# Graph attention on one core: who weighs the gathered rows, and where the small steps of the softmax run

### What is the reference?

```python
q = (feats @ Wq.T + bq).reshape(bs, NHEAD, HDIM).transpose(1, 0, 2)   # k, v alike
qe, ke, ve = q[:, c, :], k[:, r, :], v[:, r, :]       # edges are sorted by c
sim = jnp.einsum('hed,hed->eh', qe, ke) * scale
m = jax.ops.segment_max(sim, c, num_segments=bs)
p = jnp.exp(sim - m[c])
s = jax.ops.segment_sum(p, c, num_segments=bs)
out_e = (p / s[c]).T[..., None] * ve
agg = jax.ops.segment_sum(out_e, c, num_segments=bs)
return agg @ Wo.T + bo
```

### What does the change do?

The breaks of the segments (`nf`) come in one broadcast transfer per window, not eight, into a ring of three. The ring of weighted rows (`pv`) holds twelve tiles, not eight. Per window VectorE weighs 5 tiles in three instructions (it weighed 4 in two), GpSimd 1 (it weighed 2), ScalarE 10 as before. Three small steps leave VectorE: the subtraction of the maxima becomes a second matmul with a negated identity that TensorE accumulates (in place of a transpose of the difference), and the carry copy and the factor of the old sums move to ScalarE.

```diff
-            nf = sb(stack, "nf", [P, 2, P + 1])
+            nf = sb(stack, "nf", [P, 3, P + 1])
...
-            dd = sb(stack, "dd", [P, P])
+            minus = sb(stack, "minus", [P, P])
...
-            pv = sb(stack, "pv", [P, 8, NH * 33])
+            pv = sb(stack, "pv", [P, NV, NH * 33])     # NV = 12
...
             def shares(Q):
 
-                return ((0, 1), (2, 3), ()) if Q % 2 == 0 else ((), (0, 1, 2), (3,))
+                return (((0, 1), (2, 3), ()), ((), (0, 1, 2), (3,)), ((0, 1), (2, 3), ()), ((0,), (1, 2, 3), ()))[Q % 4]
...
-                        if w >= 2:
-                            e.wait_ge(S("l_bw2"), w - 1)
-                        for h in range(NH):
-                            e.dma_start(nf[h * W2:(h + 1) * W2, w % 2, :], breaks[w * W2:(w + 1) * W2, :]).then_inc(
-                                nfs.sem(w * NH + h), 16)
+                        if w >= 3:
+                            e.wait_ge(S("l_bw2"), w - 2)
+                        e.dma_start(nf[:, w % 3, :], breaks[w * W2:(w + 1) * W2, :].rearrange(
+                            "(a j) f -> a j f", a=1).to_broadcast([NH, W2, P + 1])).then_inc(nfs.sem(w), 16)
...
-                        if Q >= 2:
-                            e.wait_ge(S("l_summed"), 2 * Q - 2)
+                        if Q >= 3:
+                            e.wait_ge(S("l_summed"), 2 * Q - 4)
...
                 def back(v):
                     if 0 <= v < NW2:
-                        e.wait_ge(S("l_dd"), v + 1)
-                        e.transpose(psum[5][:, 2 * P:3 * P], dd[:, :], ident[:, :]).then_inc(S("l_td"), 1)
+                        if v == 0:
+                            e.wait_ge(S("l_begun"), 4)
+                        e.wait_ge(S("l_bw2"), v + 1)
+                        e.matmul(psum[5][:, 2 * P:3 * P], lhsT=ident[:, :],
+                                 rhs=sims[:, v % 2, :, :].rearrange("p h j -> p (h j)"), start=True, stop=False)
+                        e.matmul(psum[5][:, 2 * P:3 * P], lhsT=sc2[:, 1, :], rhs=minus[:, :], start=False,
+                                 stop=True).then_inc(S("l_td"), 1)
...
+                        e.wait_ge(S("l_run"), 2 * v + 1)
+                        e.copy(ts.rearrange("a (h k) -> a h k", h=NH)[:, :, 0],
+                               runs[:, 0, :].rearrange("a (h k) -> a h k", h=NH)[:, :, W2]).then_inc(S("l_carry"), 1)
...
                         e.activation(al[:, :], x0[:, 1, :], ACT.Exp, scale=SCALE).then_inc(S("l_al"), 1)
+                        e.wait_ge(S("l_al"), v + 1)
+                        if v:
+                            e.wait_ge(S("l_factor"), v)
+                        e.activation(x0[:, 2, :], al[:, :], ACT.Identity, bias=other[0:1, v:v + 1],
+                                     scale=head[0:1, v:v + 1]).then_inc(S("l_fa"), 1)
...
-                        e.tensor_copy(ts.rearrange("a (h k) -> a h k", h=NH)[:, :, 0], left[:, :, W2]).then_inc(
-                            S("l_carry"), 1)
...
-                        e.tensor_tensor(dd[:, :], z, sc2[:, 1, :], ALU.subtract).then_inc(S("l_dd"), 1)
-                        e.wait_ge(S("l_al"), v + 1)
-                        if v:
-                            e.wait_ge(S("l_factor"), v)
-                        e.tensor_scalar(x0[:, 2, :], al[:, :], -1.0, head[0:1, v:v + 1], ALU.add,
-                                        ALU.mult).then_inc(S("l_fa"), 1)
...
                     elif u == 2:
+                        weigh(p - 7)
                         onehots(w - 1, 0)
```

More of the change, by code:

```diff
@@ L1042, in build @@
         qw.over(NB)
-        NK, NQ, RB = 44, 8, 8
+        NK, NQ, RB, NV = 44, 8, 8, 12
         l1 = ExitStack()
@@ L1054, in build @@
         head = sb(l1, "head", [1, NW2])
+        other = sb(l1, "other", [1, NW2])
         ones = sb(l1, "ones", [1, P])
@@ L1235, in _ @@
                 e.tensor_copy(head[:, :], same[:, 3, 0:J2:W2])
+                e.tensor_scalar(other[:, :], same[:, 3, 0:J2:W2], -1.0, None, ALU.mult)
                 e.tensor_tensor(same[:, 0, 0:R2], same[:, 2, 0:R2], same[:, 3, 0:R2], ALU.mult).then_inc(
@@ L1282, in build @@
             al = sb(stack, "al", [1, NH])
-            dd = sb(stack, "dd", [P, P])
+            minus = sb(stack, "minus", [P, P])
             pp = sb(stack, "pp", [P, 2, NH, W2])
-            pv = sb(stack, "pv", [P, 8, NH * 33])
+            pv = sb(stack, "pv", [P, NV, NH * 33])
             NJ, NQD = J2 // 2, J2 // 4
             kvs, qs = Ring(sw[0:NK // 4], 4), Ring(hw[0:NQ])
-            dls, nfs, flushed = Ring(hw[8:11]), Ring(hw[11:13], NH), Ring(hw[13:21])
+            dls, nfs, flushed = Ring(hw[8:11]), Ring(hw[11:14]), Ring(hw[14:22])
             hs = tops[:, 0:PH]
@@ L1296, in shares, with weighed @@
             def shares(Q):
-                return ((0, 1), (2, 3), ()) if Q % 2 == 0 else ((), (0, 1, 2), (3,))
+                return (((0, 1), (2, 3), ()), ((), (0, 1, 2), (3,)), ((0, 1), (2, 3), ()), ((0,), (1, 2, 3), ()))[Q % 4]
+            def weighed(who, Q):
+                return sum(min(len(shares(R)[who]), 1 if who == 0 else 4) for R in range(Q + 1))
             def wait_weighed(e, Q):
[L1301 to L1304, removed]
+                e.wait_ge(S("l_wdve"), weighed(0, Q))
+                e.wait_ge(S("l_wact"), NH * weighed(1, Q))
+                if weighed(2, Q):
+                    e.wait_ge(S("l_wpool"), weighed(2, Q))
             @block.sync
@@ L1360, in _ @@
                 rows(1)
+                limits(0)
                 for p in range(STEPS + 1):
@@ L1367, in _ @@
                     if u == 3:
-                        limits(w)
+                        limits(w + 1)
                     if u % 2 == 0 and 10 <= p < NQD + 10:
@@ L1380, in weigh @@
                         e.wait_ge(S("l_pp"), w + 1)
-                        if Q >= 2:
-                            e.wait_ge(S("l_summed"), 2 * Q - 2)
-                        e.tensor_tensor(pv[:, s % 8, :].rearrange("p (h d) -> p h d", h=NH),
+                        if Q >= 3:
+                            e.wait_ge(S("l_summed"), 2 * Q - 4)
+                        e.tensor_tensor(pv[:, s % NV, :].rearrange("p (h d) -> p h d", h=NH),
                                         kv[:, s % NK, D:KVW].rearrange("p (h d) -> p h d", h=NH),
@@ L1436, in agg @@
                         for k in (2 * j, 2 * j + 1):
-                            m = e.matmul(psum[6 + j % 2][:, 0:NH * 33], lhsT=Of[:, w % 2, k % W2, :], rhs=pv[:, k % 8, :],
+                            m = e.matmul(psum[6 + j % 2][:, 0:NH * 33], lhsT=Of[:, w % 2, k % W2, :], rhs=pv[:, k % NV, :],
                                          start=(k % 2 == 0), stop=(k % 2 == 1))
@@ L1445, in turn @@
                         if v:
-                            e.wait_ge(S("l_dd"), v)
+                            e.wait_ge(S("l_bw2"), v)
                         e.transpose(psum[4][:, 0:P], sims[:, v % 2, :, :].rearrange("p h j -> p (h j)"),
@@ L1513, in weigh @@
                         e.wait_ge(S("l_pp"), w + 1)
-                        if Q >= 2:
-                            e.wait_ge(S("l_summed"), 2 * Q - 2)
+                        if Q >= 3:
+                            e.wait_ge(S("l_summed"), 2 * Q - 4)
                         for h in range(NH):
-                            e.activation(pv[:, s % 8, h * 33:h * 33 + 33],
+                            e.activation(pv[:, s % NV, h * 33:h * 33 + 33],
                                          kv[:, s % NK, D + h * 33:D + h * 33 + 33], ACT.Copy,
@@ L1573, in reduce @@
                         if Q % 4 == 0 and w >= 2:
-                            e.wait_ge(S("l_ts"), w - 1)
+                            e.wait_ge(S("l_td"), w - 1)
                         e.tensor_reduce(sims[:, w % 2, :, Q % 4 * 4:Q % 4 * 4 + 4].rearrange("p h i -> p i h"),
@@ L1584, in weigh @@
                     e.wait_ge(S("l_pp"), w + 1)
-                    if Q >= 2:
-                        e.wait_ge(S("l_summed"), 2 * Q - 2)
-                    e.tensor_tensor(pv[:, s % 8:s % 8 + n, :].rearrange("p a (h d) -> p a h d", h=NH),
+                    if Q >= 3:
+                        e.wait_ge(S("l_summed"), 2 * Q - 4)
+                    e.tensor_tensor(pv[:, s % NV:s % NV + n, :].rearrange("p a (h d) -> p a h d", h=NH),
                                     kv[:, s % NK:s % NK + n, D:KVW].rearrange("p a (h d) -> p a h d", h=NH),
@@ L1644, in inner @@
                     if 0 <= v < NW2:
-                        e.wait_ge(nfs.sem(v * NH), nfs.value(v * NH + NH - 1))
+                        e.wait_ge(nfs.sem(v), nfs.value(v))
                         e.wait_ge(S("l_ts"), v + 1)
@@ L1649, in inner @@
                         z = psum[4][:, 0:P]
-                        e.tensor_tensor_scan(sc1[:, 1, ::-1], nf[:, v % 2, 1:P + 1][:, ::-1], z[:, ::-1], -BIG,
+                        e.tensor_tensor_scan(sc1[:, 1, ::-1], nf[:, v % 3, 1:P + 1][:, ::-1], z[:, ::-1], -BIG,
```

(20 more changed lines are left out.)

### What does the profiler show before the change?

One profiled execution on the slowest core, in us unless ns is written; L12 is line 12 of the kernel. 1 busy time (PEld: TensorE's weight loads), 2 busy tenths in 40 slices (PEclk: granted clock), 3 DMA queues, 4 the chain that ended last, 5 costly groups with the idle time before them and its releaser, 6 DMA issues. The chain is left out here.

```text
span 6612.1 us, 99645 instructions
## 1 busy us (share of the span) xinstructions
PE 4333.9 (66%) x19401; PEld 3355.2 (51%) x19401; DVE 4096.7 (62%) x10862; ACT 3001.2 (45%) x11371; POOL 4833.9 (73%) x3907
## 2 busy tenths in 40 slices
PE   1356566656566656666569847777777777777767
PEld 1344445445444444444446525555555555555544
DVE  3543333333333333333346579999999999999976
ACT  0422222222222222222224428888788888888861
POOL 0588888888888888888855447777777777777730
PEclk6677777777777777777779979999989999998989
DMA  8877777777777777777788557777777778788856
GB/s 319 216 108 106 106 106 106 105 106 106 106 107 107 107 106 105 106 106 106 93 270 286 204 144 216 219 225 222 224 228 232 230 233 237 234 238 239 239 161 192
DMA packets 672076, 1141.70 MB, mean 173 GB/s; under 512 B 90146, under 2 KB 494828, under 8 KB 671478
## 3 DMA queue, kind: packets, MB, share of 16 engines
q0 software_dynamic: 381568, 691.69, 53.2%
q1 hardware_dynamic: 274835, 388.62, 18.7%
q10 hardware_dynamic: 15074, 54.95, 2.1%
HBM read 929.80 MB, written 464.23 MB: 211 GB/s over the span
## 5 line engine op out<-in xcount | busy, mean ns | idle before, releaser
L634 POOL DMA_INDIRECT sums<-mtw,posIw x1660 | 2596.7, 1564 | 604.8 <-issue 431.2
L1396 POOL DMA_INDIRECT kv<-kvt,sI x1760 | 1760.0, 1000 | 505.1 <-issue 384.1
L668 PE MATMUL ps<-h,wf 128*128 x3320 | 1341.6, 575 | 1152.1 <-ACT wf L693 1152.1
L1517 ACT ACTIVATE pv<-kv,pp 128x33 f32<-128x33 f32 x8800 | 1926.8, 308 | 242.0 <-PE ps L1437 236.1
L668 PEld LDWEIGHTS ps<-h,wf 128*128 128x128 f32 x3320 | 916.3, 289 | 1413.8 <-issue 1232.8
L702 ACT COPY mtw<-ps 128x512 f32<-128x512 f32 x830 | 485.7, 585 | 2339.9 <-DMA sums<-mtw,posIw 2269.3
L1437 PE MATMUL ps<-pv,Of 128*128 128x264 f32 x3520 | 1049.4, 449 | 610.2 <-DVE acc L1611 517.4
L756 DVE TENSOR_TENSOR posIw<-step,sT 128x8 int32<-128x8 f32 x208 | 34.8, 167 | 1798.0 <-DMA sums<-mtw,posIw 1797.5
L1437 PEld LDWEIGHTS ps<-pv,Of 128*128 128x128 f32 x3520 | 724.9, 216 | 808.9 <-issue 682.4
L1420 PE MATMUL ps<-qb,OT 128*128 x5280 | 699.6, 286 | 39.8 <-DMA qb<-qt 25.1
L652 PEld LDWEIGHTS ps<-Mw,Oh 128*128 128x128 f32 x3320 | 606.0, 257 | 234.5 <-issue 181.6
(11 more groups left out here) (216 smaller groups left out, 3911.2 us busy)
## 6 DMA issues: line engine op xcount, KB each, us to landing
qb<-qt SPq DMA_DIRECT2D x880, 192.0 KB
accd<-acc SPq DMA_DIRECT2D x880, 132.0 KB
ints<-srows SPq DMA_DIRECT2D x208, 512.0 KB
OT<-drows SPq DMA_DIRECT2D x110, 512.0 KB, 5.5
sums<-zero ACTq DMA_DIRECT2D x72, 704.0 KB, 22.5
part<-sums SPq DMA_DIRECT2D x56, 896.0 KB
kv<-kvt,sI POOLq DMA_INDIRECT x1760
sums<-mtw,posIw POOLq DMA_INDIRECT x1660
```

The source lines that it names most:

```text
L634: e.indirect_dma_start(sums[j % NS], bass.IndirectOffsetOnAxis(ap=posI[:, j // W % 3, j % W:j % W + 1], axis=0), mt[:, j % NM, :], None, c ...
L668: m = e.matmul(psum[2 + q % 4][:, j % 2 * D:j % 2 * D + D], lhsT=BT[:, g % 3, j % 4, :], rhs=h[:, bass.ds(own[j % 4], 1), :].rearrange("p ...
L1396: e.indirect_dma_start(kv[:, s % NK, :], None, kvt, bass.IndirectOffsetOnAxis(ap=sI[:, s:s + 1], axis=0)).then_inc(kvs.sem(s), 16)
L1517: e.activation(pv[:, s % 8, h * 33:h * 33 + 33], kv[:, s % NK, D + h * 33:D + h * 33 + 33], ACT.Copy, scale=pp[:, w % 2, h, s % W2:s % W2 ...
```

### What were the times without the change?

| | |
|---|---|
| time, median of 3 runs | 6626.96 us (6607.75 to 6634.46) |
| profiled execution: its own time | 6613.93 us |
| profiled execution: its span | 6612.1 us |
| mean granted TensorE clock, share of full speed | 0.815 |
| busy share, 5000 to 5400 us: TensorE, VectorE, ScalarE, GpSimd | 76%, 95%, 82%, 79% |
| DMA share in that stretch | 0.79 |
| VectorE weighing of two rows, 4600 to 6200 us | 701 ns, 0.62 us to the next start |
| first gather to last gather | about 3,890 to 6,357 us |

### What was expected?

GpSimd (early) and VectorE with its collision (late) were taken to bound the attention loop; 0.61 us on some 70 late windows and 0.25 on some 40 early ones made 53 us, giving 6,570 us, range 6,540 to 6,610.

### Faster or slower?

Faster: a run takes 1.2% less time than it did.

| | before | after |
|---|---|---|
| time, median of 4 runs each | 6624.56 us (6607.75 to 6634.46) | 6542.12 us (6538.08 to 6545.31) |
| ratio after to before | | 0.9878, 95% interval 0.9856 to 0.9899 |
| span of the profiled execution | 6612.1 us | 6543.5 us |
| first and last product of the attention loop start at | 3895.05 and 6363.48 us | 3901.98 and 6295.65 us |
| mean length of a window (their distance over 109.75 windows) | 22.49 us | 21.81 us |

What follows compares the result with a forecast made beforehand.

Steps and rivals of the forecast that it cites:

- VectorE's terms of the sum: VectorE, per window: subtraction and factor save 0.44 us, a copy 0.07, a one-row weighing costs about 0.35; net 0.16 us.
- The late gain: Some 70 late windows of the attention loop: from about 22.45 to 21.84 us, 0.61 us each.
- The early gain: Some 40 early windows, 22.1 us apart with GpSimd setting the pace: 0.25 us faster each.
- GpSimd's fullness: GpSimd's gathers and two weighings fill about 22.5 us a window; one weighing less gives about 21.3, so it runs ahead.
- The collision: Late windows: VectorE's index comparison meets a GpSimd weighing, 1.21 us instead of 0.74; ending this saves 0.45 us.
- The other side: ScalarE's two new steps delay row weights beyond the ring, some 0.3 us a window, about 6,645 us; slower 0.07.

### Why was the prediction right, and where its reasons were not?

The forecast was 6,570 us, range 6,540 to 6,610, with 0.68 for a gain of over 0.5%. The kernel took 6,542.12 us against 6,624.56: the direction and the range held, the size was too small by 28 us, and the time lies only 2 us inside the lower end of the range. The forecast added up 53 us in the attention loop; the two profiled executions differ by 75 us there. The remaining few us are less than what executions of one kernel differ by.

**The main cause.** The attention loop, 110 windows of sixteen edge tiles, is two loops tied together: GpSimd gathers and VectorE computes, and before the change they were nearly of one length and held each other up. By itself GpSimd's loop needs 21.20 us a window (all its gathers and two weighings, with VectorE's long comparisons and its weighing cut down) and VectorE's 21.89 us (with GpSimd silent after eleven quads); together they took 22.49 us. The change takes a weighing from GpSimd and small steps from VectorE, and only both together pay.

With the new shares alone (VectorE weighs a row more, GpSimd one less) the kernel took 6,616.99 us; with all the rest but the old shares 6,604.88 us; with both 6,542.12 us. In the first VectorE had a row more to weigh and took 22.60 us a window without waiting for rows (22.24 us of it its own loop with that row, 0.19 waits before two scans, the rest not accounted for); in the second VectorE waited 43.6 us before its products between 5000 and 6200 us, 32.3 of them for rows, and a window took 22.38 us. Without the small steps, but with the shares, the rings and the transfer, the kernel took 6,615.33 us; with the old rings and eight transfers, but with shares and steps, 6,546.32 us.

How much the two still cost each other does not follow from their lengths, though. Late in the loop a window of the kernel before is 0.54 us longer than VectorE's own loop, and one of the kernel after is as long as it (an estimate, below). When VectorE's one-row weighing was left out of the kernel after, its loop became shorter, but the kernel took 6,556.15 us: VectorE waited 33.0 us before its products, and a window took 22.04 us against 21.81. What decides how they meet is open.

**VectorE's terms of the sum: right.** The subtraction and the factor were to give 0.44 us, the copy 0.07, the one-row weighing to cost 0.35. In the trace after, the next product starts 0.40 us after the backward scan where it was 0.86, and the one-row weighing takes 0.35 us from start to start. An estimate of its own loop from these: VectorE's late windows by itself, 21.94 us (GpSimd silent, kernel before), less 0.46 and 0.07 and plus 0.35 is 21.76 us; the kernel after takes 21.75 us in its late windows. There VectorE runs at its own length again: the products wait 0.4 us in all from 4600 to 6200 us.

**The late gain: a little small.** 0.61 us a window were forecast, 0.45 of them from the end of a collision and 0.16 from VectorE's own steps, on some 70 windows, 43 us; measured 22.48 to 21.75, 0.73 us on 69.75 windows, 51 us. The rest of what GpSimd costs VectorE, beyond the 0.45 us of the collision, had been left out: with GpSimd silent VectorE's late windows are 0.54 us shorter.

**The early gain: the term that was mis-sized.** 0.25 us on some 40 windows was forecast, 10 us, because early windows were taken to be 22.1 us long. That was read from a single pair of comparisons. From product to product the first 40 windows average 22.51 us before and 21.91 after: 0.60 us each, 24 us. That GpSimd sets the pace there was read rightly: before the change VectorE waited 0.67 us a window before its products, mostly for gathered rows, while its comparison took 0.75 us; after it, 0.27 us. One window of a loop in which two engines drift against each other is not its pace.

**GpSimd's fullness: a wrong reading with a right consequence.** The forecast took GpSimd's 22.5 us as its own work, and expected it to fall by the length of a weighing (to 21.3 us, it wrote; 22.5 less 1.06 is 21.4) and GpSimd then to run ahead until its waits stop it. Neither happened. The 1.06 us were the mean of weighings of 0.65 us and of weighings that were held up to 1.60 us. In the kernel after GpSimd shows no pause beyond the usual 0.30 us, but a gather takes 1.02 us on average late in the loop: from 5000 to 6200 us the 598 gathers that meet none of VectorE's comparisons and weighings take 0.947 us, the other 285 take 1.18. By estimate GpSimd's loop by itself is 21.28 us in late windows with two weighings (VectorE's long operations cut down), about 20.75 with one (a weighing shifts the next gather by 0.02 + 0.65 + 0.16 - 0.30 = 0.53 us); sixteen gathers stretched by 1.022 - 0.955 us add 1.07, and that is 21.82, near the 21.75 us of a window. In the kernel after it follows VectorE through stretched gathers, not through semaphores.

**The collision: the step that failed.** Late in the loop VectorE's index comparison, which builds the one-hot matrix for the queries, started together with a weighing on GpSimd and took 1.21 us instead of 0.75. It was to be free of this once a weighing less ran on GpSimd. With just that weighing left out, and VectorE's and ScalarE's instructions untouched, the kernel took 6,613.38 us, 9 us less, not 50: the weighing that stays is the one that meets the comparison, within 0.1 us of its start in 91 of the 100 windows from 4,098 us on, and the comparison still took 1.17 us on average. A weighing less is not needed either: with the small steps off VectorE and both weighings on GpSimd the comparison took 0.76 us on average from 5000 to 6200 us. In the kernel after it took 1.2 us for fifteen windows, from 4449 to 4782 us, and 0.75 us from then on, when the two engines had drifted past each other. So the 0.45 us came, but not for the reason given; that part of the forecast was lucky. Why the changed kernel drifts past, while the kernel before and the one with just a weighing left out stay locked, is open. Less work on VectorE does not explain it: with the new shares alone VectorE had a row more to weigh than before, and the comparison took 0.76 us there too.

The Trainium skill, in SBUF — State Buffer, "Who interferes with whom", says that VectorE and GpSimd share a pair of ports, and that when operations of both need it, whichever issued first has it for its whole instruction and the other waits. The trace agrees on the waiting: a weighing on GpSimd that starts during a one-hot comparison of VectorE takes 1.60 us instead of 0.65, and the index comparison that starts with a weighing takes 1.21 us instead of 0.75. These 0.46 us are less than the 0.65 us that the weighing lasts, so a wait for the whole of it does not show. The same section of the Trainium skill infers that an operation of VectorE on two tensors does not hold up the writing of descriptors for a DMA. In this case gathers that GpSimd issued beside such operations are held up all the same: 1.62 and 1.85 us, against 0.95 us. Whether it is the writing of their descriptors or the reading of their indices that waits, no run here shows.

**The other side: did not come.** ScalarE's two new steps (0.20 and 0.39 us) were feared to delay the row weights. They raised its busy share from 82% to 87% (5000 to 5400 us), and between 4600 and 6200 us the products of the kernel after wait 0.4 us in all and VectorE's own weighings not at all.

### What carries over to other kernels?

When two engines feed each other and both look full, a change that relieves one of them can measure as next to nothing (0.1% and 0.3% here, 1.2% for both): put both halves into one trial before either is thrown away, and measure each loop alone (starve or shorten the other) to know what can be had. Look for the fullness that is borrowed: an engine whose instruction of one shape takes now 0.95, now 1.3 to 1.9 us is waiting inside its instructions, and removing some of its work can just move the wait. Read the pace of such a loop over tens of turns, not between two neighbours.

### What did the runs show of the hardware?

- Indirect gathers issued by GpSimd can be held up by VectorE's operations on SBUF tensors without any pause in the profile: 0.954 us on average with those operations cut down, 1.85 us beside two of them in one window.
- How the two meet decides who pays: a 0.65 us weighing on GpSimd costs VectorE 0.46 us when it starts together with the index comparison, and itself takes 1.60 us when it starts during a one-hot comparison of VectorE.
- Two engines that block each other in this way can stay in step for about a hundred windows: with a weighing left out on GpSimd the windows stayed at 22.4 us from about 4,100 us to the end, with the comparison at about 1.2 us in 91 of 100 windows.
